# A four-stage graph kernel: scores computed as columns, and a data check shared out as 2304, 1280 and 512 columns

**Trace summary.** One profiled execution on the slowest core, in us unless ns is written; L12 is line 12 of the kernel. 1 busy time (PEld: TensorE's weight loads), 2 busy tenths in 40 slices (PEclk: granted clock), 3 DMA queues, 4 the chain that ended last, 5 costly groups with the idle time before them and its releaser, 6 DMA issues. The chain is left out here.

```text
span 1437.3 us, 27487 instructions
## 1 busy us (share of the span) xinstructions
PE 1234.8 (86%) x8473; PEld 873.4 (61%) x8473; DVE 1210.2 (84%) x2343; ACT 593.5 (41%) x953; POOL 507.4 (35%) x273
## 2 busy tenths in 40 slices
PE   6399989999799999989998986789779787977664
PEld 3288878888588888878886765533334243323222
DVE  6989979996888888867776664799999999999996
ACT  6645544554011111122221336346637735663432
POOL 0000000000562222211210000188867867886882
PEclk9699999999899999999999999999999999999898
DMA  8389998997578888768777755388968877896982
GB/s 270 110 284 357 351 349 289 355 346 275 207 268 296 291 293 293 272 215 262 261 264 268 245 179 183 109 279 282 310 218 285 298 253 259 281 307 221 300 299 76
DMA packets 99870, 379.59 MB, mean 264 GB/s; under 512 B 11852, under 2 KB 24918, under 8 KB 91606
## 3 DMA queue, kind: packets, MB, share of 16 engines
q1 hardware_dynamic: 95624, 376.72, 76.4%
q10 hardware_dynamic: 4176, 2.10, 0.5%
HBM read 342.56 MB, written 36.21 MB: 264 GB/s over the span
## 5 line engine op out<-in xcount | busy, mean ns | idle before, releaser
L632 POOL TENSOR_TENSOR s2T<-feat,adjt 128x1024 f32<-128x1024 f32 x128 | 386.7, 3022 | 273.4 <-DVE room L1734 174.7
L676 DVE TENSOR_TENSOR_SCAN y<-PS,state,s2T 128x1024 f32<-128x1024 f32 x128 | 299.6, 2341 | 8.6 <-ACT PS L554 8.1
L461 PE MATMUL PS<-mT,idf 128*128 128x512 f32 x350 | 171.4, 619 | 56.4 <-DVE mT L669 56.4
L554 ACT ACTIVATE PS<-y2b,Aneg 128x1024 f32<-128x1024 f32 (+1 forms) x128 | 141.8, 1115 | 157.7 <-DVE y L676 156.4
L1445 ACT ACTIVATE rstd<-mv,sc 128x1 f32<-128x1 f32 x96 | 28.3, 295 | 320.3 <-DVE mv L1729 320.3
L461 PEld LDWEIGHTS PS<-mT,idf 128*128 128x128 f32 x350 | 63.4, 193 | 159.7 <-DVE mT L669 97.6
L1233 PE MATMUL PS<-y,s1T 128*128 128x262 f16 x1024 | 135.8, 281 | 28.3 <-DVE y L1586 18.4
L1723 DVE SCALAR_TENSOR_TENSOR adjt<-adjt 128x1024 f32<-128x1024 f32 (+1 forms) x86 | 145.2, 1688 | 13.8 <-DVE room L1734 10.3
L1430 ACT ACTIVATE mT<-PS 128x1024 fp8e4<-128x1024 bf16 x128 | 124.3, 1024 | 23.0 <-PE PS L1219 22.6
L1339 POOL TENSOR_TENSOR feat<-feat,k 128x1024 f32<-128x1024 f32 x4 | 7.7, 1918 | 349.0 <-DVEq L1715 349.0
L1242 PE MATMUL PS<-y,s2T 128*128 128x262 f16 x1024 | 122.7, 276 | 5.1 <-DVE y L1586 5.1
(11 more groups left out here) (243 smaller groups left out, 1839.9 us busy)
## 6 DMA issues: line engine op xcount, KB each, us to landing
adjt<-scratch_bc SPq DMA_DIRECT2D x256, 512.0 KB, 4.7
adjt<-in_adj_dram SPq DMA_DIRECT2D x32, 2048.0 KB, 10.5
adjt<-in_adj_dram SPq DMA_DIRECT2D x34, 1024.0 KB, 5.2
mT<-scratch_mT SPq DMA_DIRECT2D x64, 512.0 KB, 4.5
adjt<-in_adj_dram SPq DMA_DIRECT2D x54, 512.0 KB, 4.8
scratch_mT<-mT SPq DMA_DIRECT2D x32, 512.0 KB, 10.7
scratch_s1T<-s1T SPq DMA_DIRECT2D x32, 512.0 KB, 9.1
s1T<-scratch_s1T SPq DMA_DIRECT2D x32, 512.0 KB, 3.7
```

What stands on the lines that cost most here:

```text
L461: ins = p.matmul(PS[:, sums_at(h) + b, :], idf[:], hC[i % NHC][:, b * BANK:(b + 1) * BANK], start=False, stop=(n == DS - 1))
L554: s.activation(decay(i), half(dt4, a, h), ACT.Exp, scale=Aneg[:, h, n:n + 1]).then_inc(S["m_dA"], 1)
L632: g.tensor_tensor(dBu[:, i % 2, :], half(dtu4, a, h), BC[:, i % NB, 0, :], ALU.mult).then_inc(S["m_dBu"], 1)
L676: v.tensor_tensor_scan(hh[:, i % 4, :], decay(i), dBu[:, i % 2, :], state[:, i:i + 1], ALU.mult, ALU.add).then_inc(S["m_h"], 1)
```

**Old kernel.**

| what | value |
|---|---|
| median of 3 runs | 1439.96 us |
| the profiled execution's own time | 1439.93 us |
| its span | 1437.3 us |
| TensorE matmul (PE) busy | 1234.8 us (86%) |
| VectorE (DVE) busy | 1210.2 us (84%) |
| ScalarE (ACT) busy | 593.5 us (41%) |
| GpSimd (POOL) busy | 507.4 us (35%) |
| checks (line 1723) | 86 instructions, 145.2 us, from 373.6 to 872.8 us of the span |

**Computes.**

```python
def L0(x, h0, a, temp, adj):
    feat_1 = x @ a[:128];  feat_2 = x @ a[128:]          # the scores, two per node
    e = leaky_relu(feat_1 + feat_2.T, 0.2)
    U = softmax(where(adj > 0, e, NEG_INF), axis=1)
    prop_u = U @ x                                       # first product
    ...
    pu = U @ feat                                        # second product
    ...
x = layernorm(x + L0(x, h0, a, temp, adj))
x = layernorm(x + L1(x, adj, weight, bias))              # normalised adj @ (x W) + b
x = layernorm(x + L2(x, adj, ...))                       # relu(adj @ x @ gcn_w + b), layer norm, scan (mamba)
x = layernorm(x + L3(x, adj, W, B))                      # weights are a function of adj @ (x W + B)
```

**Modification.** The parts checked in B, C and D become 2304, 1280 and 512 columns wide. In the start the turned input is now the weights and the two vectors of `a` the moving operand, so that the scores come as columns of 128 nodes, all in one PSUM bank. VectorE copies them as soon as the last is done; two transposes of these columns and one copy of ScalarE then make the rows that go to DRAM. Four memsets of VectorE stand ahead of its wait for the scores.

```diff
-        CHECK = {"b": (0, N // 2), "c": (N // 2, 3 * N // 4), "d": (3 * N // 4, N)}
+        CHECK = {"b": (0, 9 * N // 16), "c": (9 * N // 16, 7 * N // 8), "d": (7 * N // 8, N)}
...
-            q.wait_ge(S["s_fc"], 8)
-            q.dma_start(f1d, f2row[0:1, 0:N]).then_inc(S["s_f1d"], 16)
-            q.dma_start(f2d, f2row[1:2, 0:N]).then_inc(S["s_f2d"], 16)
+            q.wait_ge(S["s_fc"], 1)
+            q.dma_start(f1d.rearrange("o (t p) -> (o t) p", p=P), f2row[0:NT, 0:P]).then_inc(S["s_f1d"], 16)
+            q.dma_start(f2d.rearrange("o (t p) -> (o t) p", p=P), f2row[0:NT, P:2 * P]).then_inc(S["s_f2d"], 16)
...
-                if b >= 4:
-                    p.wait_ge(S["s_fc"], b - 3)
-                p.matmul(PS[0:2, 4 + b % 4, :], acol[:], xT[:, b * BANK:(b + 1) * BANK], start=True, stop=True).then_inc(S["s_f"], 1)
+                for t in range(4 * b, 4 * b + 4):
+                    ins = p.matmul(PS[:, 4, 2 * t:2 * t + 2], xT[:, t * P:(t + 1) * P], acol[:], start=True, stop=True)
+                ins.then_inc(S["s_f"], 1)
...
-            for b in range(8):
-                p.wait_ge(S["s_fc"], b + 1)
-                for k in range(4):
-                    t = 4 * b + k
-                    ins = p.transpose(PS[:, 0, 2 * t:2 * t + 2], f2row[0:2, t * P:(t + 1) * P], idf[0:2, 0:2])
-            ins.then_inc(S["s_f"], 1)
-
             p.wait_ge(S["p_w"], 1)
             p.matmul(PS[:, 3, 0:2 * D], ones[:], tb[:, 0:2 * D], start=True, stop=True).then_inc(S["s_f"], 1)
+
+            p.wait_ge(S["s_red"], 1)
+            for k in range(2):
+                ins = p.transpose(PS[0:NT, 0, k * P:(k + 1) * P], f12[:, :, k], idf[:])
+            ins.then_inc(S["s_f"], 1)
...
-            def scores(b):
-                s.wait_ge(S["s_f"], b + 1)
-                s.activation(f2row[0:2, b * BANK:(b + 1) * BANK], PS[0:2, 4 + b % 4, :], ACT.Copy).then_inc(S["s_fc"], 1)
             for g in range(8):
                 s.wait_ge(S["s_tr0"], g + 1)
                 s.activation(xT[:, g * BANK:(g + 1) * BANK], PS[:, g % 3, :], ACT.Copy).then_inc(S["s_xT"], 1)
-                if g >= 2:
-                    scores(g - 2)
-            scores(6)
-            scores(7)
...
+            s.wait_ge(S["s_f"], 10)
+            s.activation(f2row[0:NT, 0:2 * P], PS[0:NT, 0, 0:2 * P], ACT.Copy).then_inc(S["s_fc"], 1)
             s.wait_ge(S["s_ex"], 1)
...
-            v.wait_ge(S["s_f"], 9)
-            ch(v.tensor_copy(f12[:, :, :].rearrange("p t k -> p (t k)"), PS[:, 0, 0:2 * NT]))
+            for y in (y1, y2):
+                ch(v.memset(y[:, :, D + 2], 1.0))
+                ch(v.memset(y[:, :, COLS + D + 2], 0.0))
+            v.wait_ge(S["s_f"], 8)
+            ch(v.tensor_copy(f12[:, :, :].rearrange("p t k -> p (t k)"), PS[:, 4, 0:2 * NT]))
...
-            v.wait_ge(S["s_f"], 10)
+            v.wait_ge(S["s_f"], 9)
...
-                ch(v.memset(y[:, :, D + 2], 1.0))
-                ch(v.memset(y[:, :, COLS + D + 2], 0.0))
```

**Effect.** New time over old: 1.0102, so slower.

With the change the kernel took 1455.37 us (median of 4 runs, 1454.2 to 1456.97) against 1440.18 us before: ratio 1.0102, 95% interval 1.0086 to 1.0118, so about 15 us slower. The profiled execution's span grew from 1437.3 to 1451.5 us, 14.2 us.

The account below looks back on a forecast made before the run. The prediction took VectorE, not only TensorE, to set the pace in the second and third stages. It summed 16.8 - 8 - 3.3 = 5.5 us more, 1445.5 us, range 1437 to 1452, with chance 0.6 of slower.

Parts of the forecast that it names:

- what the longer check costs: Second and third stages: 256 more check columns cost 0.26 us a tile, 8.4 us in each stage over 32 tiles.
- the start: Before the first tile: scores 2.2 us earlier plus 1.1 us from memsets moved into the wait, 3.3 us saved.
- what D gives back: Fourth stage: 512 fewer check columns in 32 tiles, 16.8 us less VectorE work, of which an estimated 8 us comes back.
- VectorE waits for no other engine there: Second and third stages: VectorE passes between tiles without waiting, so a longer check lengthens the tile (7.40 and 4.03 us).
- a bound, 13.5 us of idle time of TensorE: Fourth stage: TensorE's idle time, 9.8 us in one stretch and 3.7 in the other, limits what can come back.
- the 32 full weight loads: Score matmuls at the start: loading whole tiles costs TensorE part of the saving again, leaving scores an estimated 2.2 us earlier.
- The four moved memsets: Start: four memsets moved into VectorE's wait for the scores save 1.1 us.

**Why the prediction was wrong.**

Forecast were 1445.5 us, 5.5 us more than before, and a range from 1437 to 1452; measured were 1455.4, 15.2 us more. That the kernel gets slower was right, and so was what the longer check costs; the start had the wrong sign, and what D gives back was put too high.

**The main cause of the slowdown is the longer check in B and C.** VectorE's instructions of one tile stand almost end to end there, so a longer check makes the tile longer. The forecast put 0.26 us a tile, 8.4 us for each of the two stages; measured were 7.3 us in B and 7.5 in C. It also held that VectorE waits for no other engine there. In C that is nearly so, but in B VectorE waited 10.2 us in 18 tiles for a product of TensorE, and 7.9 us in 11 tiles after the change: a part of the longer check went into that wait. That this is VectorE and not the larger load was shown by leaving the loads large and letting the check read the old width: B came back to 231.3 us (231.1 before), C to 125.5 (125.1), and the kernel took 1438.2 us instead of 1452.3. With the shares of the check alone, the old scores kept, the kernel was 9.7 us slower than before (ratio 1.0067); with the new scores alone 5.6 us (ratio 1.0039).

**What D gives back was forecast as 8 us; it was 4.7.** The mechanism was right, the term too large. The run with the old width read in B and C, in which only D's check is shorter, gives 4.0 us (2.6 to 5.6) by the run times; a single trace of D says less, for with the old check D lasted 164.9 to 170.6 us in three traces and with the new one 159.7 to 163.5 in three. VectorE has 512 columns less to check in each of 32 tiles, but TensorE's wait for VectorE's tail fell only from 20.8 to 16.3 us, while VectorE's wait for the next product rose from 32.9 to 43.7: most of the relief became a wait of the relieved engine. The forecast took its 8 us from a bound, 13.5 us of idle time of TensorE between 740 and 870 us. These stretches are not D: from D's first tail to its last, 759 to 924 us, TensorE stood idle for 22.0 us, and 16.5 of them were left after the change. An engine's idle time is no measure of what a shorter check ends.

**The step that failed is the start: forecast 3.3 us earlier, measured 4.7 us later at the first tile's mask, of which 3.4 us were left at B.** (Traces with the old start have B's first tail at 381.9 to 384.6 us, those with the new one at 386.4 and 387.0, so the 3.4 are good to a microsecond or two.) The forecast let the 32 full weight loads cost a part of what the dropped copies and transposes save, and priced all this as if TensorE kept the rate that it had before. It did not. Unchanged instructions show it: the four turns (transposes) of an input block take 0.66 us before and 1.09 after, the broadcasts of the first score 1.98 and 3.76. Before, TensorE alternated turns with matmuls that moved 512 columns, and was at the faster rate from 9 us on. After, it alternates the same turns with pairs of a full weight load and a matmul of 2 columns, and stays at the rate of its first microseconds until the scores are done, and through the broadcasts that follow. With nothing changed but 128 columns moved instead of 2, the four turns took 0.60 us, the scores were copied at 18.4 us instead of 25.5, and the kernel took 1436.9 us against 1448.2. The first mask then came 4.7 us earlier than before and B's first tail 4.5, more than the 3.3 forecast. So the columns that replaced rows were a good idea spoiled by the rate. What in TensorE sets the rate these runs do not show beyond that.

Which rate it was follows from a stretch where the profile does mark it. Before, TensorE stood still for 5.2 us until 30.72 us; from 30 to 33 us the granted clock is 0.50, the 1.2 GHz level, and 16 turns of the adjacency take 1.86 us; at 23.57 us 32 of them took 1.95, a ratio of 1.9, that of the broadcasts above (3.76 to 1.98). So the slow start is, by its durations, at the 1.2 GHz level; no column marks it. In the start itself the column reads 1.00 in every kernel, also where all takes twice as long, so there the durations were read and not the column. The rows and the window before at that stretch, and the window after in the start (the clock is the third figure from the right):

```profile
23.57 1.95 PE L1219 MATMUL PS<-idb,adjt 128*128 128x128 bf16 x32
30.72 1.86 PE L1219 MATMUL PS<-idb,adjt 128*128 128x128 bf16 x16 [5.20 <-ACT mT L1430]
...
30.00:33.00 3.00, 1.86 (x16) 1.55 (x16) 2.90 (x11) 3.00 (x4) 0.00 (x0) 0.50 0.98 421
```

```profile
9.00:15.00 6.00, 6.00 (x31) 6.00 (x30) 5.89 (x9) 1.35 (x3) 0.00 (x0) 1.00 1.08 411
```

The Trainium skill, page "TensorE: Matmul & The Clock Gate", section "What's actually happening", says that the throttled state is the default and that activity releases it; by that rule the start would have to begin at the lower rate, and the trace agrees: the first eight turns take 1.97 us before and after, 0.25 each, and later, where the rate was higher, 0.60 to 0.66 for four, 0.15 to 0.17 each. That activity releases it the trace of the change does not bear out as it stands: TensorE was busy without a break from 5.3 to 29 us, and the broadcasts at 25.2 us still took the long time, 3.76 us. The same page, section "Seeing it yourself", warns that recorded clock events can be unreliable; the 1.00 in the start beside doubled durations agrees with that.

A second path was overlooked altogether, and by it the slow rate cost more than at the copy, which came only 2.3 us later. The copy of the scores no longer stands behind the broadcasts on TensorE, but the matmul that VectorE's next reduction needs still does: VectorE waited 3.53 us for it, where before it did not wait there (and 1.21 us with 128 columns moved, so at the faster rate too a part of the earlier copy is lost again). The four moved memsets gave the forecast 1.1 us.

**The sum.** 3.4 (start, as left at B) + 7.3 + 0.2 (between B and C) + 7.5 - 0.8 (between C and D) - 4.7 + 1.3 (the scan) = 14.2 us, the growth of the span. The forecast had -3.3 + 16.8 - 8 = 5.5. Of the 8.7 us between them the start makes 6.7 and D 3.3; B and C were 2.0 less than forecast, and the rest is small. The 1.3 us of the scan stay unexplained; they are no more than that part varies by between these traces (512.7 to 514.9 us).

**What to carry to other kernels.**

Before work is moved between stages, add up one tile of the engine that does it, from one instruction to the same one of the next tile: an engine that is busy 84% in the mean can be serial in a stage, and then most of what is put there is paid (here 14.8 of 16.8 us), while what is taken from a stage in which it then waits for another engine comes back only in part (here 4 to 5 of 16.8 us). Take the bounds of a stage from the first and last instruction of the same line, so that an idle time is read over the whole of it. A new form of matmul is not priced by rows of another form: look in the trace at what it does to the rate of the unchanged instructions beside it, and compare the duration of one and the same instruction in both traces before believing a clock column.

**What the runs showed of the hardware that had not been expected.**

- TensorE kept its lower rate for more than 20 us of unbroken work, from 5.3 us into the broadcasts at 25.2 us, when that work was loads of 128x128 f32 weights with matmuls of 2 columns between turns (four turns 1.09 us); with 128 columns it had left that rate by 10.5 us (0.60 us). 64 times the moved columns made the score matmuls of four tiles faster, 1.06 instead of 1.71 us.
- The granted clock reads 1.00 over the first 25 us whatever the rate was; the first mark of a lower one comes only when TensorE has stood still (before: 0.72 from 29 to 30 us and 0.50 from 30 us on, after its last matmul ended at 25.5 us).
- The length of D goes with the granted clock of one stretch in it, 20 us that begin 80 to 81 us after the first tail. With the old check it was 0.95, 0.84 and 0.76 in a D of 164.9 (before), 167.3 (new scores, 128 columns moved) and 170.6 us (new scores, 2 columns); with the shorter check 1.00, 1.00 and 0.83 in one of 160.2 (the change), 159.7 (old scores) and 163.5 us (old scores, and the old widths read in B and C). The profiles do not show what sets this, nor which of the two is the cause.
